# Queries and keys projected straight into transposed form, in a transformer layer whose opening part is rebuilt

## The chip, the cores and the metric

One core of a Trainium2 chip runs the whole layer. The metric is the device time of one execution in microseconds (us). PE is TensorE (matmuls), DVE is VectorE, ACT is ScalarE, POOL is GpSimd, SP is SyncE, which here only issues DMAs.

## The reference, cut to what matters

```python
x, xn = L0_attn_x, _layernorm(x)                    # (8, 1024, 256), float32
q, k, v = heads(xn @ Wq + bq), heads(xn @ Wk + bk), heads(xn @ Wv + bv)   # 16 heads of 16
q = q * cos + rotate_half(q) * sin                  # halves of 8: (-x2, x1)
k = k * cos + rotate_half(k) * sin
att = (q @ k.T + bias[bucket(i - j)]) / 4           # causal, then softmax
y = softmax(att) @ v ;  attn = y @ Wp + bp
# FFN: 16 columns of 64 neurons; a top-1 gate over the columns; gelu; projection; layer norm
out = x + attn + ffn(xn)
```

## The kernel before

The 1024 positions of a batch are cut into four chunks of 256. **The front** of a chunk normalizes x (`stats`, `center`), transposes it on PE (`x_turn`, giving `xn_t`, features on partitions), projects queries and keys (`qk`, begun by `qk_begun`), values (`v`), and the gate (`hidden`, `gate`). Before the change `qk` has `xn_t` as stationary and the weights as moving operand: one bank holds 128 positions x 512 features. DVE empties the bank and adds the bias, POOL rotates (`rot`), PE transposes the result back (`qk_turn`, four 128x128 transposes for 128 positions), ACT takes the bf16 high part out of the bank, DVE the remainder (`left`), ACT and POOL the next two parts (`middle`). The three bf16 parts go to DRAM (`parts_d`) and come back stacked as `stack_q` and `stack_k`, six partial products in one matmul.

**Attention** runs in 32 groups: 8 batches by 4 groups of 4 heads. A group has 40 `score` steps, which I call slots 0 to 39: PE fills one of three ring tiles, DVE adds the near bias (not in slots 12 to 23, which have none), ACT takes the exponential. `pv` multiplies the probabilities with v. The maxima for the next group's softmax come from 40 `row` stages (PE makes a tile, DVE adds the bias and reduces), spread over the plan by `with_rows`, which weighs the stages with the tables `PE_TIME` and `DVE_TIME`. A group also carries one chunk's front, five chunks ahead (`LEAD`), and one chunk's FFN (`neurons`, `columns`).

All engines walk the same list of stages in order; each does its share of a stage, after waiting on semaphores. `BESIDE` says which stages stand behind which slot:

```python
          11: [('qk_begun', 0), ('qk', 0)],
          15: [('qk_begun', 1)],
          16: [('qk', 1)],
          17: [('hidden', None)],
          23: [('qk_turn', 0)],
          25: [('left', 0), ('middle', 0)],
          30: [('qk_turn', 1)],
```

`prologue()` is the list ahead of the first group: fronts of five chunks (g = -5 to -1), the first FFN pieces and the first group's rows. `shift_turn`, a transpose of the negated maxima, ends the prologue and each group's plan. 27 of the 32 groups carry a front.

Of the kernel before, what the change touches and what calls it, by code (L numbers as in the profile page):

```python
# [53 lines left out]
F32 = mybir.dt.float32  # L54
# [4 lines left out]
P = 128  # L59
B, T, C = 8, 1024, 256  # L60
H, D = 16, 16
# [34 lines left out]
SETUP = 2  # L96
# [14 lines left out]
ROW_AT = {row: at for at, row in enumerate(ALL_ROWS)}  # L111
FIRST_LATE = (0, LATE[0])
PV_AFTER = 8
# [27 lines left out]
          23: [('qk_turn', 0)],  # L141
# [4 lines left out]
          30: [('qk_turn', 1)],  # L146
# [10 lines left out]
FIRST = ["stats", "center", "x_turn", "qk_begun 0", "qk 0", "qk_begun 1", "qk 1", "v 0", "v 1", "hidden", "gate"]  # L157
# [3 lines left out]
FINAL = [stage for stage in BETWEEN if stage.split()[0] not in ("next", "later")]  # L161
# [4 lines left out]
FRONT = {"x_turn", "qk_begun", "qk", "v", "hidden", "gate", "choose", "tie", "qk_turn", "left", "middle"}  # L166
# [4 lines left out]
BANKED = {"x_turn", "qk", "v", "gate", "qk_turn", "mask_turn", "o_turn", "shift_turn",  # L171
# [3 lines left out]
           "project_begun": 9, "hidden": 9, "qk_turn": 4, "mask_turn": 2, "o_turn": 4, "y_turn": 4,  # L175
           "project": 9}
DVE_TIME = {"score": 2, "center": 7, "qk": 6, "v": 5, "gate": 1, "choose": 3, "tie": 4, "choice": 3,
# [32 lines left out]
class Order:  # L210
# [7 lines left out]
    def add(self, stage, g, arg=None):  # L218
        needs = self.used.get(NEEDS.get(stage))
        if stage in ("left", "middle"):  # L220
            needs = self.used["qk_turn", arg]
# [59 lines left out]
def prologue():  # L281
# [14 lines left out]

    for stage in FIRST:
        add(stage, -LEAD)
        if stage == "x_turn":
            o.add("stats", -4)  # L300
    between(-5, {})
    between(-4, {"middle 1": [("load_q", -2, None), ("load_k", -2, None)],
                 "next hidden": [("skip", -2, None)]})
    pieces = [[(stage, -2, arg) for stage, arg in NEURONS[k:k + N_PIECES]] for k in range(0, len(NEURONS), N_PIECES)]
    between(-3, {**dict(zip(("next x_turn", "next qk 0", "next qk 1", "next v 1"), pieces)),
                 "middle 1": [("load_q", -1, None), ("load_k", -1, None)], "next gate": [("rest_in", -1, None)]})
    early = len(EARLY) * GH
    rows = [[("row", -1, row) for row in ALL_ROWS[k:k + 2]] for k in range(0, early, 2)]
    between(-2, {**dict(zip(("choose", "left 0", "middle 0", "next qk 1", "next v 1", "next gate"), rows)),
                 "middle 1": [("load", -2, None), ("load_v", -2, None)]})  # L310
    plan = [(stage, int(arg[0]) if arg else None) for stage, *arg in map(str.split, FINAL) if stage not in FRONT_BEHIND]
    plan += [("y2_stats", None), ("ffn_in", None), ("load", None), ("widen", None), ("finish", None)]
    plan += [("skip", None), ("load_v", None), ("stats", None)] + NEURONS + [("center", None)]
    for stage, arg in [("columns", k) for k in range(C_PIECES)]:
        o.add(stage, -1, arg)
    done = early
    for at, (stage, arg) in enumerate(plan):
        o.add(stage, 0 if stage in FRONT_AHEAD else -1, arg)
        upto = early + (len(ALL_ROWS) - early) * (at + 1) // len(plan)
        for row in ALL_ROWS[done:upto]:  # L320
            o.add("row", -1, row)
        done = upto
    o.add("shift", -1)
    o.add("shift_turn", -1)
# [3 lines left out]
def layer_kernel(nc, a, out):  # L328
    ctx = ExitStack()
    with ctx:  # L330
# [16 lines left out]
        sheared_d = nc.dram_tensor("sheared_d", (2, H, P, SHEAR), F32, kind="Internal").ap()  # L347
# [10 lines left out]
        b_qkv = sb("b_qkv", [P, 3 * C])  # L358
# [8 lines left out]
        rotary = sb("rotary", [P, NT, 3, D // 2])  # L367
# [23 lines left out]
        qk = sb("qk", [P, CT, 2 * C])  # L391
        rot = sb("rot", [P, CT, 2 * C])
        parts = [sb(f"part{i}", [P, 2 * KC, CH], BF16) for i in range(3)]
        left = sb("left", [P, 2 * KC, P])
# [33 lines left out]
        probs = sb("probs", [P, PROBS, GH, HALF])  # L428
        o_sb = sb("o_sb", [P, HALF])
# [10 lines left out]

        weights_in = sem("weights_in")
        columns_in = sem("columns_in")
# [26 lines left out]
        rest_ready = sem("rest_ready")  # L469
        rope_step = sem("rope_step")  # L470
# [3 lines left out]
        mid_ready = sem("mid_ready")  # L474
        lo_ready = sem("lo_ready")
# [81 lines left out]

        block = ctx.enter_context(nc.Block())
# [3 lines left out]
        def _(sp):  # L562
# [7 lines left out]
            def load_x(fb, c):  # L570
# [5 lines left out]
            first_in = [  # L576
                (ident[:, :], a["ident"]), (rank[:, :], every(a["rank"], E)),
                (rotary[:, :, :, :], a["rotary"]),
                (w_qkv[:, :, 0:C], a["Wq"].rearrange("(k p) n -> p k n", p=P)),
# [15 lines left out]
            with nc.allow_non_contiguous_dma(reason="one bias per partition, once"):  # L595
                for dst, src in first_in:
                    sp.dma_start(dst, src).then_inc(weights_in, 16)
# [38 lines left out]
            def body(stages, b, bank_n, ring_n):  # L636
                for stage, g, arg, banks, rings, needs in stages:
# [49 lines left out]
                    elif stage == "x_turn":  # L687
# [4 lines left out]
                        if not isinstance(n, int) or n + 2 < B * NC:  # L692
                            load_x(*((fb, c + 2) if c + 2 < NC else (fb + 1, c + 2 - NC)))
# [762 lines left out]
```

## Time and profile before

| | before |
|---|---|
| median of 3 runs | 2019.31 us (2018.33 to 2022.06) |
| the profiled execution: its own time | 2020.97 us |
| its span, first to last instruction | 2019.2 us |
| PE busy | 1838.5 us, 91% |
| DVE busy | 1602.9 us, 79% |
| ACT busy | 1112.2 us, 55% |
| POOL busy | 647.7 us, 32% |

The busy times overlap; the engine with the largest share is not by that alone the bound, since each stretch of the program has its own. Matmuls are pipelined: where a row of the timeline starts before the row ahead has ended, the distance between the starts is what the work costs PE. Each float32 matmul of the program is two PE instructions in the trace, except a transpose, which is one.

### The profile page before, as it was taken

The page shows a single profiled execution, that of the slowest core. Times are in us where ns is not written, and L with a number is a line of the kernel's source. Part 1 is how long each engine was busy: PE and PEld are TensorE (multiplying, and loading weights), DVE is VectorE, ACT ScalarE, POOL GpSimd, SP SyncE. Part 2 cuts the span into 40 slices and gives each one's busy share as a digit, 9 for nine tenths or more (in the row PEclk, how much of TensorE's full clock was granted, in tenths as well). Part 3 has the DMA queues.
Part 4 walks back from the last instruction along what each step waited for, and adds up shares of the span by engine and source line. Part 5 has one row for each costly group of instructions (what it writes and reads, how often), then busy time and mean ns, then how long its engine had stood idle before and what let it go on. Part 6 is the DMA issues. An engine that isn't in the chain of part 4 may idle for free.

```text
span 2019.2 us, 34843 instructions
## 1 busy us (share of the span) xinstructions
PE 1838.5 (91%) x10854; PEld 1022.5 (51%) x10854; DVE 1602.9 (79%) x5475; ACT 1112.2 (55%) x2146; POOL 647.7 (32%) x848
## 2 busy tenths in 40 slices
PE   4778999999999999999999999999999999999977
PEld 1445555555555545555555555555445555545433
DVE  2467888888888888888888888888888888778783
ACT  2324555665555566655566655555665555655544
POOL 5742223333322333332233333223333323311110
PEclk9789999999999999999999999999999999999997
DMA  8741322332233322333223322333223332222101
GB/s 223 217 124 58 90 81 70 116 97 77 82 90 102 91 89 82 93 93 105 69 83 116 94 81 83 90 99 94 89 81 94 92 100 67 80 85 69 59 12 48
DMA packets 216963, 184.97 MB, mean 92 GB/s; under 512 B 61931, under 2 KB 196475, under 8 KB 216780
## 3 DMA queue, kind: packets, MB, share of 16 engines
q1 hardware_dynamic: 216780, 182.75, 30.5%
q8 instruction: 88, 1.44, 0.3%
q14 instruction: 95, 0.78, 0.1%
HBM read 115.23 MB, written 72.94 MB: 93 GB/s over the span
## 4 chain that ended last, share of the span: by engine, by line
PE 64%; DVE 21%; issue 5%; ACT 5%; DMA 2%; SPq 2%; POOL 1%; DVEq 0%; ACTq 0%; POOLq 0%
PE o_bank L1069 11%; PE rows L1085 11%; PE scores L1052 9%; PE bank L1155 9%; PE scores L1144 8%; PE bank L1098 7%; DVE maxima L1242 4%; DVE scores L1216 4%; PE bank L1173 3%; ACT probs L937 3%; DVE rows L1237 2%; PE scores L1146 2%; DVE left L1351 1%; PE scores L1106 1%; DMA x<-in_x_dram 1%
## 5 line engine op out<-in xcount | busy, mean ns | idle before, releaser
L937 ACT ACTIVATE probs<-scores 128x512 f32<-128x512 f32 (+1 forms) x1280 | 672.5, 555 | 552.2 <-DVE scores L1216 313.1
L1242 DVE TENSOR_REDUCE maxima<-rows 128x1 f32<-128x384 f32 (+4 forms) x896 | 479.6, 551 | 174.2 <-PE rows L1085 173.3
L1052 PE MATMUL scores<-stack_q,stack_k 99*128 99x512 bf16 (+3 forms) x1536 | 436.0, 333 | 76.2 <-ACT probs L937 69.1
L1085 PE MATMUL rows<-stack_k,stack_q 96*128 96x256 bf16 (+3 forms) x2048 | 462.2, 292 | 14.7 <-DVE maxima L1242 4.5
L1237 DVE CUSTOM_DVE_ANT_0 rows<-rows,near_rows 128x256 f32<-128x256 f32 (+1 forms) x1024 | 393.9, 431 | 45.3 <-PE rows L1085 42.5
L1085 PEld LDWEIGHTS rows<-stack_k,stack_q 96*128 96x128 bf16 x2048 | 176.4, 98 | 356.0 <-issue 129.8
L1216 DVE TENSOR_TENSOR scores<-scores,near_cols 128x256 f32<-128x256 f32 x768 | 323.9, 432 | 18.3 <-PE scores L1052 17.5
L1069 PE MATMUL o_bank<-probs,v_aug 128*32 128x512 f32 (+3 forms) x3072 | 318.9, 503 | 2.8 <-ACT probs L937 2.8
L1155 PE MATMUL bank<-w_proj,act_t 128*128 128x256 f32 x1024 | 256.2, 383 | 23.1 <-DVE y L1272 23.1
L1144 PE MATMUL scores<-again,w_cols 128*128 128x256 f32 x1024 | 274.0, 390 | 0.0
L1052 PEld LDWEIGHTS scores<-stack_q,stack_k 99*128 99x128 bf16 x1536 | 142.3, 98 | 233.1 <-ACT probs L937 161.6
L997 ACT ACTIVATE act_t<-scores,b_cols 128x256 f32<-128x256 f32 x256 | 107.3, 470 | 206.9 <-PE scores L1146 206.6
L1098 PE MATMUL bank<-w_qkv,kept 128*128 128x512 f32 (+1 forms) x496 | 204.5, 518 | 10.2 <-DVE qk L1298 9.9
L1155 PEld LDWEIGHTS bank<-w_proj,act_t 128*128 128x128 f32 x1024 | 187.2, 190 | 52.3 <-DVE y L1272 31.5
L1144 PEld LDWEIGHTS scores<-again,w_cols 128*128 128x128 f32 x1024 | 183.1, 192 | 28.6 <-issue 4.7
L869 POOL TENSOR_TENSOR part<-left,part 128x512 bf16<-128x512 f32 x64 | 74.1, 1157 | 291.2 <-ACT part L980 291.1
L1237 DVE DVE_READ_ACCUMULATOR2_ANT maxima<- 128x1 f32 x1024 | 144.3, 141 | 0.0
L885 POOL TENSOR_SCALAR norm<-moments 128x2 f32<-128x2 f32 x32 | 7.2, 225 | 381.1 <-issue 380.4
L794 POOL TENSOR_SCALAR norm<-moments 128x2 f32<-128x2 f32 x32 | 7.0, 218 | 374.5 <-issue 370.8
L1069 PEld LDWEIGHTS o_bank<-probs,v_aug 128*32 128x32 f32 x3072 | 67.4, 109 | 93.0 <-issue 52.5
L1098 PEld LDWEIGHTS bank<-w_qkv,kept 128*128 128x128 f32 x496 | 87.9, 195 | 40.4 <-issue 16.7
L855 POOL TENSOR_TENSOR rot<-qk,rot 128x512 f32<-128x512 f32 x64 | 98.8, 1543 | 5.0
(112 smaller groups left out, 2001.4 us busy)
## 6 DMA issues: line engine op xcount, KB each, us to landing
parts_d<-part SPq DMA_DIRECT2D x96, 256.0 KB, 2.3
stack_q<-parts_d SPq DMA_DIRECT2D x384, 64.0 KB, 2.9
stack_k<-parts_d SPq DMA_DIRECT2D x384, 64.0 KB, 2.7
kept_d<-kept SPq DMA_DIRECT2D x31, 512.0 KB, 2.9
again<-kept_d SPq DMA_DIRECT2D x31, 512.0 KB, 3.5
x<-in_x_dram SPq DMA_DIRECT2D x32, 256.0 KB, 3.4
v_d<-v SPq DMA_DIRECT2D x32, 256.0 KB, 2.4
rest<-in_x_dram SPq DMA_DIRECT2D x32, 256.0 KB, 4.3
```

Source lines behind the costliest of these rows:

```text
L855: pool.tensor_tensor(r4, qk[:, t, :].rearrange("p (g h d) -> p g h d", h=GH, d=D), r4, ALU.add) \
L937: act.activation(probs[:, (g * NS + s) % PROBS, h, 0:width], ring[(rings + ring_n[1]) % RING][:, 0:width], ACT.Exp, scale=float(D) ** -0.5 ...
L997: ins = act.activation(act_t[:, mm, :], ring[(rings + ring_n[1]) % RING][:, m * CH:(m + 1) * CH], ACT.Gelu, bias=b_cols[:, mm:mm + 1])
L1052: ins = pe.matmul(ring[(rings + ring_n[1]) % RING][:, c0:c0 + w], stack_k[g % 2][:, h, kb * P:(kb + 1) * P], stack_q[g % 2][:, h, q0:q0 + ...
L1069: ins = pe.matmul(o_bank[32 * h:32 * h + 32, HALF - w:HALF], v_aug[g % 2][:, kb, h, :], probs[:, (g * NS + s) % PROBS, h, c0:c0 + w], star ...
L1085: ins = pe.matmul(tile[:, at:at + k1 - k0], stack_q[ag % 2][0:STACK, h, qb * P:(qb + 1) * P], stack_k[ag % 2][0:STACK, h, k0:k1], start=Tr ...
L1098: ins = pe.matmul(bank[:, 0:cols.stop - cols.start], normed(g)[1][:, k, arg * P:(arg + 1) * P], w_qkv[:, k, cols], start=(k == 0), stop=(k ...
L1144: pe.matmul(dst, w_cols[:, k, mm * P:(mm + 1) * P], ffn_t[:, k, :], start=(k == 0), stop=False)
L1155: ins = pe.matmul(bank[:, t * C:(t + 1) * C], act_t[:, m, t * P:(t + 1) * P], w_proj[:, m, :], start=(m == 0), stop=(m == EM - 1))
L1216: dve.tensor_tensor(tile[:, 0:2 * P], tile[:, 0:2 * P], near, ALU.add))
L1237: ins = dve.tensor_tensor_reduce(tile[:, at:at + w], tile[:, at:at + w], near_rows[:, ag * GH + h, 2 * P - w:2 * P], 1.0, LOWEST, ALU.add, ...
L1242: ins = dve.tensor_reduce(maxima[:, part, m:m + n], tile[:, at:at + n * w].rearrange("p (n w) -> p n w", w=w), AX.X, ALU.max)
```

## The change

Queries and keys are projected with the weights as stationary and `xn_t` as moving operand, so they leave PE transposed. The weight columns are sorted first (`sort_weights`), so that one 128-partition tile holds the first halves of all 16 heads and a second one the second halves. ACT empties the bank and adds the bias, now one number per partition. The rotation then works across the two tiles, with cos and sin of each position in a table `turns` of the same layout, loaded by DMA per chunk (256 KB). `qk_turn` is gone; `cast` (ACT) takes the bf16 high part from SBUF, and `left` reads only SBUF. Each index of `qk`, `cast`, `left` and `middle` now means queries (0) or keys (1) of all 256 positions, not a half of the positions. In the prologue DVE rotates the keys (`turn 1`) and POOL the queries; in the groups POOL rotates both.

The prologue is rebuilt: loads are in five lists, x first; setup loads are issued from ACT's queue; the shear table in DRAM has 32 rows for 128 (1.5 MB for 6 MB written); the near biases come in 16 pieces, of which the last 12 follow the fourth chunk; FFN weights are loaded chunk by chunk; the angle tables are made by 16 PE transposes; all neurons of a first FFN chunk follow the fourth front, beside rows; `load_part` loads stacks for one chunk.

```diff
-          23: [('qk_turn', 0)],
+          23: [('cast', 0)],
-BETWEEN = ["next center", "choose", "next x_turn", "qk_turn 0", "left 0", "middle 0", "later stats", "tie",
-           "next qk_begun 0", "next qk 0", "qk_turn 1", "left 1", "choice", "middle 1", "next qk_begun 1", "next qk 1",
-           "mask_turn", "next v 0", "next v 1", "next hidden", "next gate"]
+BETWEEN = ["next center", "cast 0", "left 0", "choose", "cast 1", "left 1", "next x_turn", "middle 0", "later stats", "tie",
+           "middle 1", "next qk_begun 0", "next qk 0", "choice", "next qk_begun 1", "next qk 1", "next v 0",
+           "next turn 1", "next v 1", "next hidden", "mask_turn", "next gate"]
-DVE_TIME = {"score": 2, "center": 7, "qk": 6, "v": 5, "gate": 1, "choose": 3, "tie": 4, "choice": 3,
+DVE_TIME = {"score": 2, "center": 7, "v": 5, "gate": 1, "choose": 3, "tie": 4, "choice": 3,
...
+    between(-5, {"next gate": [("skip", -2, None)]})
+    between(-4, {"next v 1": [("load_q", -2, None), ("load_k", -2, None)]})
+    between(-3, {"next v 1": [("load_part", -2, 2)]})
...
+    spread(each(-2, "cast 0, left 0, middle 0, cast 1, left 1, middle 1") + [("load_part", -2, 3)], [])
+    spread(neurons[0] + each(-1, "center"), rows[0])
+    spread(each(-2, "choose, load_v") + each(-1, "x_turn, qk_begun 0, qk 0") + each(-2, "tie")
+           + each(-1, "qk_begun 1, qk 1") + each(-2, "choice") + each(-1, "v 0, v 1, load_q, load_k, rest_in")
+           + each(-2, "mask_turn") + each(-1, "hidden, gate"), rows[1])
+    spread(columns + each(-1, "choose, cast 0, left 0, middle 0, y2_stats, ffn_in, cast 1, left 1, middle 1, tie, "
+                          "load, skip, widen, load_v") + [("stats", 0, None)] + neurons[1][:4], rows[2])
+    spread([("shift", -1, None)] + neurons[1][4:] + each(-1, "finish, shift_turn") + [("center", 0, None)], [])
...
+        def by_sin(n, r):
+            return [(rot[:, r, s, :], qk[:, r, 1 - s, :], turns[:, n % 2, 1, :], ALU.mult) for s in range(KC)]
+        def by_cos(n, r):
+            cos = turns[:, n % 2, 0, :].rearrange("p (o t) -> p o t", o=1).to_broadcast((P, KC, CH))
+            return qk[:, r], qk[:, r], cos, ALU.mult
+        def added(r):
+            return [(rot[:, r, s, :], qk[:, r, s, :], rot[:, r, s, :], op) for s, op in enumerate((ALU.subtract, ALU.add))]
...
+                        if arg == NC - 1:
+                            load_near(0, near_cols, 0, GH, near_in)
+                            load_near(1, near_rows, GH, H, near_in)
+                            load_near(0, near_cols, GH, H, near_in)
...
@@ ScalarE
+                    elif stage == "qk":
+                        act.wait_ge(bank_filled[i], use + 1)
+                        wait(act, lo_ready, n * KC + (arg + 1 - KC))
+                        for s in range(KC):
+                            ins = act.activation(qk[:, arg, s, :], bank[:, s * CH:(s + 1) * CH], ACT.Identity,
+                                                 bias=b_qk[:, arg * KC + s:arg * KC + s + 1])
+                        ins.then_inc(bank_drained[i], 1)
+                    elif stage == "cast":
+                        rotated(act, n, arg)
+                        act.activation(parts[0][:, KC * arg:KC * arg + KC, :], rot[:, arg], ACT.Copy).then_inc(hi_ready, 1)
...
@@ TensorE
+                            half = 0 if stage == "qk_begun" else 1
+                            cols = (arg * KC + half) * P
+                            for k in range(KC):
+                                ins = pe.matmul(bank[:, half * CH:(half + 1) * CH], w_qkv[:, k, cols:cols + P],
+                                                normed(g)[1][:, k, :], start=(k == 0), stop=(k == KC - 1))
-                    elif stage == "qk_turn":
-                        pe.wait_ge(rot_ready, n * CT + (arg + 1))
-                        for q in range(2 * KC):
-                            ins = pe.transpose(bank[:, q * P:(q + 1) * P], rot[:, arg, q * P:(q + 1) * P],
-                                               ident[:, :])
...
@@ VectorE
-                    elif stage == "qk":
-                        dve.tensor_tensor(qk[:, arg, :], bank[:, :], b_qkv[:, 0:2 * C], ALU.add) \
-                            .then_inc(bank_drained[i], 1)
+                    elif stage == "turn":
+                        for operands in by_sin(n, 1):
+                            ins = dve.tensor_tensor(*operands)
+                        dve.tensor_tensor(*by_cos(n, 1)).then_inc(turn_step, 1)
+                        for operands in added(1):
+                            ins = dve.tensor_tensor(*operands)
...
-                        dve.tensor_tensor(left[:, :, :], bank[:, :].rearrange("p (q n) -> p q n", n=P),
-                                          parts[0][:, :, arg * P:(arg + 1) * P], ALU.subtract) \
+                        dve.tensor_tensor(qk[:, arg], rot[:, arg], parts[0][:, KC * arg:KC * arg + KC, :], ALU.subtract) \
```

First place: PE in a group, from slot 20 on. `bank<-w_gate` is the gate, `o_sb` the `o_turn`, `ident,rot` is `qk_turn 0`, `scores` are score steps and `rows` the row stages. Before:

```order
L1112 MATMUL bank<-w_gate,hid_t 128x16 x2
L1162 MATMUL bank<-ident,o_sb 128x128 x4
L1052 MATMUL scores<-stack_q,stack_k 128x512 x2
L1085 MATMUL rows<-stack_k,stack_q 128x256 x2
L1118 MATMUL bank<-ident,rot 128x128 x4
L1052 MATMUL scores<-stack_q,stack_k 128x512
L1085 MATMUL rows<-stack_k,stack_q 128x384
L1069 MATMUL o_bank<-probs,v_aug 32x512 x4
```

The same place of the changed kernel:

```order
L1243 MATMUL bank<-w_gate,hid_t 128x16 x2
L1287 MATMUL bank<-ident,o_sb 128x128 x4
L1168 MATMUL scores<-stack_q,stack_k 128x512 x2
L1206 MATMUL rows<-stack_k,stack_q 128x384
L1168 MATMUL scores<-stack_q,stack_k 128x512
L1185 MATMUL o_bank<-probs,v_aug 32x512 x4
```

The four transposes are gone, and the rows have come about one place forward.

Second place: ACT in a group, slots 12 to 23 (`probs` are the exponentials, `o_sb` is `o_out`, `hid_t` the gelu of `hidden`, `part<-bank` the high part behind `qk_turn 0`). Before:

```order
L937 ACTIVATE probs<-scores 128x384 x3
L937 ACTIVATE probs<-scores 128x512 x5
L945 ACTIVATE o_sb<-o_bank 128x512
L937 ACTIVATE probs<-scores 128x512
L956 ACT_TABLE_LOAD
L956 ACTIVATE hid_t<-scores,b_hid 128x256
L937 ACT_TABLE_LOAD
L937 ACTIVATE probs<-scores 128x512 x4
L961 ACTIVATE gate_th<-gate_in 128x32
L937 ACTIVATE probs<-scores 128x512 x2
L971 ACTIVATE part<-bank 128x4x128
```

The same place of the changed kernel:

```order
L1037 ACTIVATE probs<-scores 128x384 x3
L1075 ACTIVATE qk<-bank,b_qk 128x256 x2
L1037 ACTIVATE probs<-scores 128x512 x5
L1045 ACTIVATE o_sb<-o_bank 128x512
L1075 ACTIVATE qk<-bank,b_qk 128x256 x2
L1037 ACTIVATE probs<-scores 128x512
L1058 ACT_TABLE_LOAD
L1058 ACTIVATE hid_t<-scores,b_hid 128x256
L1037 ACT_TABLE_LOAD
```

Two pairs of activations have come in, one between slots 11 and 12, the other between slots 16 and 17, ahead of the two table loads around `hidden`.

## Rows read from the trace of the kernel before

**Rows 1.** Busy time in stretches: stretch, its length, engines' busy us, PEclk, DMA share, GB/s.

```profile
0.00:166.00 166.00, 106.46 (x373) 59.53 (x374) 74.87 (x231) 43.03 (x80) 86.95 (x115) 0.85 0.62 174
400.00:800.00 400.00, 377.22 (x2291) 212.10 (x2294) 339.40 (x1167) 236.72 (x456) 139.55 (x182) 1.00 0.29 88
```

**Rows 2.** The instructions of one line, the transposes of `shift_turn`.

```profile
L1128 PE MATMUL bank<-ident_b,shift_p x32: 219/219/228, 165.7 to 1966.3; 128*96 128x128 bf16 x32
```

**Rows 3.** Timeline of PE in one group: start, us, instruction, count, [idle before].

```profile
423.89 1.02 PE L1098 MATMUL bank<-w_qkv,kept 128*128 128x512 f32 x2
...
424.75 0.38 PE L1052 MATMUL scores<-stack_q,stack_k 99*128 99x512 bf16 x1
...
425.14 1.03 PE L1106 MATMUL scores<-kept,w_hid 128*128 128x256 f32 x4
...
429.52 0.39 PE L1052 MATMUL scores<-stack_q,stack_k 99*128 99x512 bf16 x1
...
431.24 0.60 PE L1118 MATMUL bank<-ident,rot 128*128 128x128 f32 x4
431.68 0.38 PE L1052 MATMUL scores<-stack_q,stack_k 99*128 99x512 bf16 x1
```

**Rows 4.** Timeline of ACT in the same group.

```profile
414.78 0.66 ACT L950 ACTIVATE kept<-bank 128x256 f32<-128x256 f32 x2
...
423.80 0.60 ACT L945 ACTIVATE o_sb<-o_bank 128x512 f32<-128x512 f32 x1 [0.22 <-PE o_bank L1069]
425.17 0.60 ACT L937 ACTIVATE probs<-scores 128x512 f32<-128x512 f32 x1 [0.77 <-PE scores L1052]
...
428.87 2.06 ACT L937 ACTIVATE probs<-scores 128x512 f32<-128x512 f32 x4
...
433.91 0.60 ACT L937 ACTIVATE probs<-scores 128x512 f32<-128x512 f32 x1 [0.63 <-DVE scores L1214]
...
451.91 0.84 ACT L997 ACTIVATE act_t<-scores,b_cols 128x256 f32<-128x256 f32 x2
```

**Rows 5.** Timeline of POOL in the same group.

```profile
435.83 1.15 POOL L869 TENSOR_TENSOR part<-left,part 128x512 bf16<-128x512 f32 x1 [2.74 <-ACT part L980]
445.59 1.16 POOL L869 TENSOR_TENSOR part<-left,part 128x512 bf16<-128x512 f32 x1 [8.61 <-ACT part L980]
```

**Rows 6.** Timeline of DVE in the same group.

```profile
434.40 0.68 DVE L1351 TENSOR_TENSOR left<-bank,part 128x512 f32<-128x512 f32 x1
...
441.55 0.69 DVE L1351 TENSOR_TENSOR left<-bank,part 128x512 f32<-128x512 f32 x1
```

**Rows 7.** Groups of instructions by line: busy us, mean ns, idle before.

```profile
L1298 DVE TENSOR_TENSOR qk<-bank,b_qkv 128x512 f32<-128x512 f32 x64 | 44.0, 687 | 30.5 <-PE bank L1098 30.5
```

**Rows 8.** Timeline of PE in the prologue.

```profile
24.32 1.09 PE L1092 MATMUL bank<-ident,again 128*128 128x128 f32 x4 [3.55 <-DVE again L1291]
...
55.72 3.78 PE L1098 MATMUL bank<-w_qkv,kept 128*128 128x512 f32 x4 [8.63 <-DVE qk L1298]
...
66.30 0.63 PE L1092 MATMUL bank<-ident,kept 128*128 128x128 f32 x4 [1.81 <-DVE kept L1291]
...
78.20 0.59 PE L1112 MATMUL bank<-w_gate,hid_t 128*128 128x16 f32 x4 [0.66 <-ACT hid_t L956]
...
158.80 1.03 PE L1144 MATMUL scores<-again,w_cols 128*128 128x256 f32 x4
```

**Rows 9.** Costliest groups of the page: the row stages on DVE.

```profile
L1242 DVE TENSOR_REDUCE maxima<-rows 128x1 f32<-128x384 f32 (+4 forms) x896 | 479.6, 551 | 174.2 <-PE rows L1085 173.3
L1237 DVE CUSTOM_DVE_ANT_0 rows<-rows,near_rows 128x256 f32<-128x256 f32 (+1 forms) x1024 | 393.9, 431 | 45.3 <-PE rows L1085 42.5
L1237 DVE DVE_READ_ACCUMULATOR2_ANT maxima<- 128x1 f32 x1024 | 144.3, 141 | 0.0
```

**Rows 10.** Timeline of DVE in the prologue.

```profile
53.50 0.75 DVE L1278 BATCH_NORM_STATS2 stats<-x 128x6 f32<-128x256 f32 x2 [9.21 <-DMA x<-in_x_dram]
...
70.07 0.86 DVE L1324 TENSOR_TENSOR tied<-logits,top 128x32 f32<-128x32 f32 x1
```

More of the change, by code:

```diff
@@ L219, in add @@
         needs = self.used.get(NEEDS.get(stage))
-        if stage in ("left", "middle"):
-            needs = self.used["qk_turn", arg]
+        if stage == "turn":
+            needs = self.used["qk", arg]
         if stage == "gate":
@@ L295, in between, with spread, each @@
                 o.add(stage, at, arg)
+    def spread(stages, rows):
+        done = 0
+        for at, (stage, g, arg) in enumerate(stages):
+            o.add(stage, g, arg)
+            upto = len(rows) * (at + 1) // len(stages)
+            for row in rows[done:upto]:
+                o.add("row", -1, row)
+            done = upto
+    def each(g, text):
+        return [(stage, g, int(arg[0]) if arg else None) for stage, *arg in map(str.split, text.split(", "))]
     for stage in FIRST:
@@ L300, in prologue @@
             o.add("stats", -4)
[L301 to L323, printed above, removed]
@@ L324, in prologue @@
-    o.add("shift_turn", -1)
+    between(-5, {"next gate": [("skip", -2, None)]})
+    between(-4, {"next v 1": [("load_q", -2, None), ("load_k", -2, None)]})
+    between(-3, {"next v 1": [("load_part", -2, 2)]})
+    early, last = GH * len(EARLY), GH * len(LAST)
+    rows = FIRST_ROWS[:early], FIRST_ROWS[early:-last], FIRST_ROWS[-last:]
+    neurons = [[(stage, g, arg) for stage, arg in NEURONS] for g in (-2, -1)]
+    columns = [("columns", -1, k) for k in range(C_PIECES)]
+    spread(each(-2, "cast 0, left 0, middle 0, cast 1, left 1, middle 1") + [("load_part", -2, 3)], [])
@@ L610, in _ @@
+            load_x(0, 0)
+            with nc.allow_non_contiguous_dma(reason="one bias per partition, once"):
+                for dst, src in qk_weights:
+                    sp.dma_start(dst, src).then_inc(qk_weights_in, 16)
+            load_x(0, 1)
+            with nc.allow_non_contiguous_dma(reason="one bias per partition, once"):
+                for dst, src in first_weights:
+                    sp.dma_start(dst, src).then_inc(weights_in, 16)
             sp.sem_inc(result_out[0], 16)
@@ new lines, in load_late, with load_near @@
+            def load_late(first, last):
+                with nc.allow_non_contiguous_dma(reason="one bias per partition, once"):
+                    for dst, src in late_weights[first:last]:
+                        sp.dma_start(dst, src).then_inc(columns_in, 16)
+            def load_near(r, near, first, last, landed):
+                for p in range(0, P, SHEARED):
+                    sp.dma_start(near[p:p + SHEARED, first:last, :],
+                                 bass.AP(sheared_d.tensor, (r * H + first) * SHEARED * SHEAR + P - r - p,
+                                         [[SHEAR - 1, SHEARED], [SHEARED * SHEAR, last - first], [1, 2 * P]])) \
+                        .then_inc(landed, 16)
@@ L857, in body @@
+                        for operands in added(arg):
+                            ins = pool.tensor_tensor(*operands)
+                        ins.then_inc(rot_ready, 1)
                     elif stage == "rest_in":
@@ L1232, in body @@
                             alone(dve)
[L1233 removed]
+                        for kind, qb, c0, *far in ROW_TILES[k][1]:
                             m = h * NT + qb
```

354 lines of the change are left out of this document (220 added, 134 removed).

## The prediction, on record before the run

> **What bounds the kernel now.** I read the stretches first, then where groups end, then one group's timeline engine by engine. The first 166 us are unlike the rest: PE is busy 106.46 us of them, POOL 86.95, DVE 74.87, at a granted PE clock of 0.85; no engine is full. Later PE is busy 377.22 us of 400 at full clock and DVE 339.40 [rows 1]. `shift_turn` first comes at 165.7 us, which ends the prologue, and last at 1966.3 us [rows 2]: 31 groups of 58.1 us lie between, and a tail of 53 us. So there are two sums, one for the prologue, which waits, and one for the groups, which PE bounds.
>
> In a group, the reader is to see the starts on PE. The two instructions of a 512-wide matmul at 423.89 are followed by a score at 424.75: 0.86 us for them. The four transposes at 431.24 are followed at 431.68: 0.44 us, not the 0.60 of the row [rows 3]. PE has hardly a gap, but it waits on the ring in places: ACT's exponentials are queued at 428.87 behind the two table loads around `hidden`, the first of the four ends about 429.47, and PE's score starts at 429.52 [rows 3, 4].
>
> **The groups, part by part.**
>
> PE loses two `qk_turn` per front: 2 x 0.44 = 0.88 us. The projection keeps its cost. Before, it is 512 columns twice (1.02 us as shown); now it is 256 columns four times, and the four 256-wide instructions of `hidden` show 1.03 us [rows 3]. Twice as many weight loads are needed, as many per column as `hidden` has, so its row includes that.
>
> ACT gains two pairs of activations, 128x256 from PSUM with a bias. No such pair is in the trace; bounds are the pair of copies, 0.66 us, and the pair of gelus, which has a per-partition bias too, 0.84 us [rows 4]. I take 0.84 us, since the form is the same. The first pair stands behind slot 11. There ACT next waits for a score anyway, and I cost it at nothing; without that cover it would be 0.84. The second stands behind slot 16 and ahead of slot 17. Its matmuls end at 423.89 + 1.02 = 424.91. ACT is free at 423.80 + 0.60 = 424.40, so the pair runs from 424.95 to 425.79, and the exponential that began at 425.17 begins 0.62 us late. Behind it stand both table loads, the gelu and four exponentials, which have no gap until the 0.63 us before 433.91 [rows 4]; and PE's scores wait for them. So PE is later by up to 0.62 us. The gap of 0.63 then takes up ACT's delay. The transposes of slot 23 lie in the same stretch, so of their 0.44 us nothing may be seen, and those of slot 30 give theirs. Per front: 0.88 - 0.62 = 0.26 us.
>
> DVE loses two bias adds of 0.687 us, 1.37 us per front, for which it waited another 30.5 us in all [rows 7]. DVE is not the bound of the whole group, but between slots 24 and 39 it sets when the exponentials come. I give this 0.1 us per front (nothing to 0.5). With it the groups give 0.36 us per front, x 27 fronts = about 9 us. Bounds: with none of ACT's delay seen by PE 0.88 x 27 = 24 us gained; with both pairs of 0.84 wholly on PE's path (1.68 - 0.88) x 27 = 22 us lost; the first pair's cover makes the latter far off, and I use 11 lost for the range.
>
> `left` now has two SBUF operands. DVE's add of 128x32 at 70.07, both operands in SBUF, took 0.86 us while POOL was rotating, against 0.69 for sixteen times as many elements from PSUM at 441.55 [rows 6, 10]. So such an operation can be held by POOL for up to one POOL instruction. At the two `left`, 434.40 and 441.55 [rows 6], POOL is idle: its next instruction starts at 435.83 after 2.74 us of nothing, that is from 433.09, and the next but one at 445.59 after 8.61 us of nothing [rows 5]. I cost it at nothing. With the cover gone (rotation 1.3 us later) it would be up to 1.16 us per front [rows 5].
>
> The Trainium skill, "SBUF — State Buffer", section "SBUF: two separate sides", says that DVE with two SBUF inputs and a GpSimd operation that reads SBUF exclude each other for a whole instruction. By it each `left` that meets a rotation waits, and the time would be that of the rival below; by the trace's idle POOL it is the sum above.
>
> SP issues one more DMA of 256 KB per front; the queue's share is 0.29 [rows 1], so nothing.
>
> **The prologue.** Three things hold it now. DVE waits 9.21 us for an x that lay behind the shear's DMAs [rows 10], and PE's next projection starts only at 55.72 after 8.63 us idle [rows 8]. POOL rotates 512 features for both halves, one after the other. And most of the rows come last.
>
> I build the new one up. The first transposes are at 24.32 [rows 8]; PE now needs six small loads but makes angle tables (16 transposes, four times the 1.09 of four transposes at this clock [rows 8]), so I put them at 21 us. A front without waits took PE from 66.30 to 78.20 + 0.59 = 12.5 us [rows 8]. The rotation of keys on DVE meets POOL's (the hold above), but it is off the path from `qk` to `hidden` for the most part. Four fronts: 21 + 4 x 12.5 = 71 us. From there DVE has the rows: (479.6 + 393.9 + 144.3) / 32 = 31.8 us [rows 9]. The rest of DVE's work was 74.87 - 31.8 = 43 us for five fronts and the first FFN [rows 1, 9], 8.6 us per front; the fifth front and the FFN's part are put at 11 us. That makes 114 us. The last four neurons stages and `shift_turn` follow, 4 x 1.03 [rows 8] and the short bf16 part, 6 us: 120. Waits: I add 10 us, since one FFN chunk (`again`) is now read behind 12 near-bias DMAs of 3.5 MB, and PE stands at the neurons until it is there; an estimate from the 9.21 us that x waited in the same way [rows 10]. So `shift_turn` at 130 us for 165.7, 36 us less. Bounds: no waits and shorter fronts, 116 (50 less); twice the waits and 14 us per front, 146 (20 less). The tail changes nothing.
>
> **Sum.** 36 + 9 = 45 us off the profiled span of 2019.2 us. That execution took 2020.97 us, 1.7 more than the median of 2019.31; I take the change off the median: 1974 us.
>
> **The rivals.**
> *All of PE's saving is kept and the prologue has next to no waits.* For it: ACT is idle for 0.77 us before the exponential of slot 17 [rows 4], and DVE's relief shortens the exponentials' waits. Against it: the exponentials behind the table loads have no gap. 24 + 48 = 72 us: 1947. Chance 20%.
> *ACT takes the place of the transposes.* Each front loses on ACT what it gains on PE; only the prologue pays: 2019 - 36 = 1983, to 1994 if 11 us are lost. Chance 20%.
> *The new prologue waits on its DMAs.* The near biases, 3.5 MB behind the fourth chunk, push back stacks, v and the FFN chunk as the shear did x. The price is another 9 to 20 us in the prologue: about 1995 to 2005. Chance 8%.
> *`left` is held by POOL.* If POOL's rotation, which follows a DMA, ends 1.3 us later or more, each `left` waits about 1.2 us in the stretch where DVE sets the pace; 27 x 2 x 1.16 = 63 us lost against 45 gained: 2037, slower. It decides from 0.83 us per `left`. The idle of 8.61 us speaks against it for the second `left`. Chance 2%.
> *The change doesn't do what it says.* The transposes are gone from PE's order, so this is out, save that planner shifts could move rows into DVE's full stretch; within 0.2% of before, 1%.
>
> **How the numbers follow.** The forecast of 1974 (about 1960 to 1983) has a chance of 49%. The range takes its terms' bounds: 50 + 24 gives 1945, 20 - 0 gives 1999; with the rivals at both ends I take 1944 to 2000. A difference below 0.2%, 4 us, is about what a measurement of this kernel can't tell from none. Faster by more: 49 + 20 + 20 + 8 = 97%; within: 1%; slower: 2%.
>
> **What the new profile would show.** `shift_turn` first near 130 us (right between 116 and 146). From it to the last, 31 groups of 57.8 us, 9 us less in all. No transposes of `rot`. In slots 16 to 21, the pair of activations at 0.84 us or less and the exponential of slot 17 about 0.6 us later against PE's `hidden`. `left` at 0.6 to 0.7 us. A `left` well over 0.7, PE idle before scores grown by more than 20 us, or a DMA as releaser of 10 us in the prologue would each show a step wrong.

## The result, and the profile after

The changed kernel took 2011.66 us (median of 7 runs) against 2019.31 before; the ratio is 0.9953, interval 0.9936 to 0.997. It is faster by 0.5%, and 38 us slower than forecast, outside the range. The profiled execution took 2011.66 us too, with a span of 2009.8.

The stretches of the changed kernel, with the columns of [rows 1]: first the prologue up to its own end, then two stretches inside it, then the same 400 us of groups.

```profile
0.00:142.00 142.00, 100.82 (x391) 68.13 (x391) 80.65 (x251) 52.09 (x104) 71.22 (x98) 0.83 0.72 189
20.00:40.00 20.00, 15.34 (x49) 11.60 (x50) 9.70 (x29) 7.06 (x15) 10.91 (x16) 0.67 0.61 191
50.00:70.00 20.00, 15.61 (x50) 11.94 (x51) 12.14 (x40) 10.40 (x22) 13.08 (x18) 0.69 0.63 170
400.00:800.00 400.00, 369.49 (x2253) 214.69 (x2252) 324.88 (x1119) 241.37 (x474) 134.69 (x190) 1.00 0.31 91
```

In the last row PE is busy 7.7 us less and DVE 14.5 us less than in [rows 1], and yet these 400 us hold less of the program: the work was taken off, and waits came in its place. Where they came is told by `shift_turn`, which [rows 2] shows from 165.7 to 1966.3:

```profile
L1253 PE MATMUL bank<-ident_b,shift_p x32: 219/219/310, 141.1 to 1957.9; 128*96 128x128 bf16 x32
```

The prologue is 24.6 us shorter (165.7 - 141.1); `e3_both`, `e5_turn_23` and `e6_turn_30` below share one prologue, and their first `shift_turn` came at 143.6, 143.5 and 148.1 us, so a single profile tells this to some 4 or 5 us. The 31 groups between the first and the last take 1816.8 us for 1800.6, so they *lose* 16.2. The tail is 1.0 shorter: 24.6 - 16.2 + 1.0 = 9.4 us of span. Taken group by group, from ACT's copy of one `shift_turn` result to the next, the loss stands in one kind. The groups come in turns of four kinds, by the FFN work that they carry; the two with `y_turn` and `project` have medians of 61.09 and 61.06 us for 60.05 and 59.67 before, the two other kinds 57.84 and 57.98 for 58.11 and 57.83.

The waits of PE, over the whole run (what waited, for whom: us in all, times, longest). The first was 69.1 us in 123 times before; the one on `like` did not exist:

```profile
PE scores L1168 <- ACT probs L1037: 97.5, 159, 1.8
PE rows L1206 <- DVE maxima L1375: 10.6, 20, 1.8
PE bank L1243 <- DVE like L1455: 8.3, 4, 2.8
PE scores L1269 <- DMA b_cols<-in_b_cols_dram: 3.7, 1, 3.7
```

Now one such group of the changed kernel, from 315.53 to 376.62, at slots 28 to 31: DVE, then ACT (start, us, instruction, count, [idle before]).

```profile
353.03 0.42 DVE L1353 TENSOR_TENSOR scores<-scores,near_cols 128x256 f32<-128x256 f32 x1
353.50 0.69 DVE L1534 TENSOR_TENSOR result<-bank,result 128x512 f32<-128x512 f32 x1
354.11 0.42 DVE L1375 CUSTOM_DVE_ANT_0 rows<-rows,near_rows 128x256 f32<-128x256 f32 x1
...
354.83 0.79 DVE L1353 TENSOR_TENSOR scores<-scores,near_cols 128x256 f32<-128x256 f32 x2
356.48 0.69 DVE L1497 TENSOR_TENSOR qk<-rot,part 128x512 f32<-128x512 f32 x1 [0.85 <-ACT part L1082]
```

```profile
353.48 0.60 ACT L1037 ACTIVATE probs<-scores 128x512 f32<-128x512 f32 x1 [1.59 <-DVE scores L1353]
355.33 0.60 ACT L1037 ACTIVATE probs<-scores 128x512 f32<-128x512 f32 x1 [1.25 <-DVE scores L1353]
355.82 0.62 ACT L1082 ACTIVATE part<-rot 128x512 bf16<-128x512 f32 x1
357.55 0.49 ACT L1037 ACTIVATE probs<-scores 128x384 f32<-128x384 f32 x1 [0.61 <-DVE scores L1353]
```

The same place of the kernel before, DVE and then ACT:

```profile
378.83 0.69 DVE L1389 TENSOR_TENSOR result<-bank,result 128x512 f32<-128x512 f32 x1
379.44 0.42 DVE L1216 TENSOR_TENSOR scores<-scores,near_cols 128x256 f32<-128x256 f32 x1
379.77 0.42 DVE L1237 CUSTOM_DVE_ANT_0 rows<-rows,near_rows 128x256 f32<-128x256 f32 x1
```

```profile
379.89 0.60 ACT L937 ACTIVATE probs<-scores 128x512 f32<-128x512 f32 x1 [0.48 <-DVE scores L1216]
```

Before, the bias of score 29 (379.44) follows the result's addition at once, and the exponential waits 0.48 us. In the changed kernel DVE works, after the result's addition at 353.50, on a near `row` (two pieces, 0.72 us) before the bias of score 29. So exponential 29 starts at 355.33 after 1.25 us of nothing. `cast 1` stands behind exponential 29 in ACT's order, DVE's `left 1` waits 0.85 us for `cast 1`, and the biases of the next scores stand behind `left 1`. One row in another place thus holds ScalarE and then VectorE itself. Nothing in the diff's stages asks for it: `with_rows` weighs the stages by `PE_TIME` and `DVE_TIME`, and the change took `qk_turn` (4) out of the one and `qk` (6) out of the other.

### The profile page after: what moved, and what is told of

Same layout as the page of the kernel before. It is cut to its first block, busy times and chain, and to the rows that moved or that the text cites. A ratio compares the mean times of both kernels' runs of the same rounds, so it can differ in the third digit from the quotient of the medians.

```text
span 2009.8 us, 34962 instructions
## 1 busy us (share of the span) xinstructions
PE 1813.0 (90%) x10870; PEld 1050.3 (52%) x10870; DVE 1574.7 (78%) x5438; ACT 1153.9 (57%) x2278; POOL 628.9 (31%) x890
## 4 chain that ended last, share of the span: by engine, by line
PE 55%; DVE 27%; ACT 10%; issue 5%; DMA 1%; SPq 1%; DVEq 0%; ACTq 0%; POOL 0%; POOLq 0%
PE o_bank L1185 10%; PE rows L1206 10%; PE scores L1269 9%; PE bank L1280 7%; PE scores L1168 7%; DVE scores L1353 6%; DVE rows L1375 5%; DVE maxima L1380 5%; ACT probs L1037 4%; PE bank L1230 3%; PE bank L1298 3%; PE scores L1271 2%; ACT L1058 2%; PE bank L1224 1%; DVE scores L1355 1%
## 5 line engine op out<-in xcount | busy, mean ns | idle before, releaser
L1380 DVE TENSOR_REDUCE maxima<-rows 128x1 f32<-128x512 f32 (+4 forms) x896 | 479.4, 552 | 225.2 <-PE rows L1206 224.1
L1168 PE MATMUL scores<-stack_q,stack_k 99*128 99x512 bf16 (+3 forms) x1536 | 425.1, 331 | 108.4 <-ACT probs L1037 97.5
L1353 DVE TENSOR_TENSOR scores<-scores,near_cols 128x256 f32<-128x256 f32 x768 | 319.6, 432 | 21.4 <-PE scores L1168 21.1
L957 POOL TENSOR_TENSOR part<-qk,part 128x512 bf16<-128x512 f32 x64 | 74.2, 1159 | 289.5 <-ACT part L1088 289.5
L1230 PE MATMUL bank<-kept,w_qkv 128*128 128x256 f32 x496 | 135.7, 402 | 3.2 <-ACT kept L1050 3.2
L1230 PEld LDWEIGHTS bank<-kept,w_qkv 128*128 128x128 f32 x496 | 93.6, 200 | 20.9 <-issue 6.8
L891 POOL TENSOR_TENSOR y2n<-y2n,gain 128x256 f32<-128x256 f32 x64 | 45.3, 728 | 139.6 <-DVE y2n L1527 139.6
```

The source lines that it names most:

```text
L957: pool.tensor_tensor(parts[2][:, KC * t:KC * t + KC, :], qk[:, t], parts[1][:, KC * t:KC * t + KC, :], ALU.subtract).then_inc(lo_ready, 1)
L1168: ins = pe.matmul(ring[(rings + ring_n[1]) % RING][:, c0:c0 + w], stack_k[g % 2][:, h, kb * P:(kb + 1) * P], stack_q[g % 2][:, h, q0:q0 + ...
L1230: ins = pe.matmul(bank[:, half * CH:(half + 1) * CH], w_qkv[:, k, cols:cols + P], normed(g)[1][:, k, :], start=(k == 0), stop=(k == KC - 1))
L1353: dve.tensor_tensor(tile[:, 0:2 * P], tile[:, 0:2 * P], near, ALU.add))
L1380: ins = dve.tensor_reduce(maxima[:, part, m:m + n], tile[:, c0:c0 + n * w].rearrange("p (n w) -> p n w", w=w), AX.X, ALU.max)
```

## The experiments

Times are medians against the kernel before on the same chip; "the 27 groups" are those with a front, from the first `shift_turn` on, in the profiled execution (1591.5 us before, 1607.2 in the changed kernel). There is one profile of each kernel, and such a sum varies: `e7_busy` has the groups of `e3_both`, and its 27 took 1588.3 us for 1581.2. A difference of less than some 7 us between two sums is therefore not an effect by itself; the medians of the kinds are steadier.

**The rows alone, in both directions.** First the changed kernel with its old weights, and with it the kernel before with the new ones:

```
 # e1_rows, on the changed kernel
-PE_TIME = {"score": 2, "pv": 9, ...      +PE_TIME = {"score": 2, "cast": 4, "pv": 9, ...
-DVE_TIME = {"score": 2, "center": 7, ... +DVE_TIME = {"score": 2, "center": 7, "qk": 6, ...
 # e4_before_rows, on the kernel before: "qk_turn": 4 and "qk": 6 taken out
```

> The changed kernel with the two weights of the planner given back (cast 4 on TensorE, qk 6 on VectorE), so that the score rows stand at the slots where the kernel before had them; nothing else differs. Theory R (the moved rows cost): in a group with y_turn and project the exponentials of scores 29 and 30 come 0.95 us later than before, because a row stands ahead of score 29 on VectorE; that goes here, the such groups fall from 61.1 to 60.2 us and the whole gets 8 to 20 us shorter than the changed kernel, 1992 to 2004. Theory A (ScalarE's two pairs of activations cost, wherever the rows stand): the groups stay at 61.1 and the time within 4 us of 2011.7.

> The kernel before with the same two weights set to nothing (qk 0 on VectorE, qk_turn 0 on TensorE), so that the rows stand as in the changed kernel; nothing else differs. Theory R: the rows ahead of score 29 cost here too: 8 to 20 us slower than 2019.3. Theory A: within 4 us of it.

`e1_rows`: 1999.05 us, ratio 0.9897 (0.9878 to 0.9917), 11 us less than the changed kernel's 0.9953. `e4_before_rows`: 2038.59 us, ratio 1.0087 (1.0073 to 1.0101), 17 us slower than before with nothing but rows moved. The difference stands where the loss stood: the two kinds with projections fall from 61.06 and 61.09 us to 59.80 and 60.18 in `e1_rows`, and rise from 59.67 and 60.05 to 60.83 and 61.14 in `e4_before_rows`. In `e1_rows` the same place of the same group reads, DVE and then ACT:

```profile
359.87 0.69 DVE L1534 TENSOR_TENSOR result<-bank,result 128x512 f32<-128x512 f32 x1
360.47 0.42 DVE L1353 TENSOR_TENSOR scores<-scores,near_cols 128x256 f32<-128x256 f32 x1
360.80 0.42 DVE L1375 CUSTOM_DVE_ANT_0 rows<-rows,near_rows 128x256 f32<-128x256 f32 x1
...
362.08 0.69 DVE L1497 TENSOR_TENSOR qk<-rot,part 128x512 f32<-128x512 f32 x1
```

```profile
360.93 0.60 ACT L1037 ACTIVATE probs<-scores 128x512 f32<-128x512 f32 x1 [0.49 <-DVE scores L1353]
```

The bias of score 29 stands ahead of the row again, exponential 29 waits 0.49 us, `left` not at all. The group takes 60.17 us for 61.09. And `e4_before_rows`, which has no other part of the change, shows the stall itself:

```profile
383.64 0.60 ACT L937 ACTIVATE probs<-scores 128x512 f32<-128x512 f32 x1 [1.25 <-DVE scores L1216]
384.76 0.69 DVE L1351 TENSOR_TENSOR left<-bank,part 128x512 f32<-128x512 f32 x1 [0.82 <-ACT part L971]
```

The cause is shown both ways. What is left of the change in `e1_rows`' 27 groups can't be told from nothing: 1594.6 us for 1591.5, in the longest of its five executions (2008.32 us).

**Who empties the bank.** VectorE in one addition, for both banks or for the second alone:

```
 # e2_dve_empties, e3_both (with e1_rows' weights); e8_second_dve: only where arg == 1, with the weights
-act.activation(qk[:, arg, s, :], bank[:, s * CH:(s + 1) * CH], ACT.Identity, bias=b_qk[...])   # s = 0, 1
+dve.tensor_tensor(qk[:, arg], bank[:, :] as (P, 2, CH), b_qk[:, 2 * arg:2 * arg + 2] over CH, ALU.add)
```

> The changed kernel, but VectorE adds the bias and empties both banks of queries and keys in one instruction of 512 columns each (some 0.69 us, 1.4 per front), and ScalarE's four activations per front are gone; the rows stand as in the changed kernel. Theory A: the exponential of slot 17, 0.86 us later than before in group 4, comes back to its place, and the groups lose 0.3 to 0.9 us each: 1985 to 2002 us. Theory R: the second loss at slots 29 to 31 stays and VectorE gets fuller: within 5 us of 2011.7, or slower.

> Both edits together: VectorE empties the banks, rows where the kernel before had them. What is left of the change in the 31 groups is then the four transposes taken off TensorE (0.88 us per front), the casts read from SBUF and the rotation's layout. If the change lost its gain to ScalarE and the rows, this is the fastest: 57.2 to 57.7 us per group, 1965 to 1985 us. If the groups' 0.5 us come from something else (the rotation, clock, the casts), it stays above 2000.

> e1_rows with only the second bank of a front (the keys, slot 16) emptied by VectorE with one addition of 0.69 us; ScalarE keeps the first pair (slot 11). If the second pair on ScalarE, between the exponentials of slots 16 and 17, is what delays the groups (0.62 us forecast, 0.86 us seen in group 4), this has all of e3_both's gain over e1_rows or more: 1988 to 1995 us. If the first pair costs as much, it lies half way between e1_rows and e3_both (2.0 to 2.6 us above e3_both) or above.

`e2_dve_empties`: 2000.51 us, ratio 0.99 (0.9883 to 0.9917): with the rows left where the change put them, taking both pairs off ScalarE gives 11 us. `e3_both`: 1995.05 us, 0.9866 (0.9849 to 0.9883), 27 groups in 1581.2 us. That is 10 us above what was expected of it: its 31 groups take 57.80 us on average, above the 57.2 to 57.7, so VectorE and the rows together were not all; what is missing is under the transposes, below. `e8_second_dve`: 1990.21 us, 0.9833 (0.9813 to 0.9853), 27 groups in 1581.8 us, the same as with both. So the first pair on ScalarE costs nothing, as forecast, and the second costs all: 1594.6 - 1581.8 = 12.8 us, 0.47 per front. The ratios of the whole times, 0.9897 and 0.9833, differ by as much (13 us), and the medians of the four kinds by 0.15 to 0.52. ACT of `e1_rows` in the group from 499.74, then of `e8_second_dve` in the one from 492.95:

```profile
524.03 0.84 ACT L1075 ACTIVATE qk<-bank,b_qk 128x256 f32<-128x256 f32 x2 [0.43 <-PE bank L1230]
524.76 0.60 ACT L1037 ACTIVATE probs<-scores 128x512 f32<-128x512 f32 x1
525.37 1.28 ACT L1058 ACT_TABLE_LOAD   x1
```

```profile
517.49 0.60 ACT L1037 ACTIVATE probs<-scores 128x512 f32<-128x512 f32 x1 [0.87 <-PE scores L1168]
518.10 1.28 ACT L1058 ACT_TABLE_LOAD   x1
```

Counted from the group's start the exponential of slot 17 comes at 25.02 us in the one and at 24.54 in the other. DVE does the same work in 0.69 us, in a place where nothing waits for DVE.

**What the transposes were worth.** Four idle transposes of a constant, read by nobody, put back at either slot:

```
 # e5_turn_23: 23: [('spare', 0), ('cast', 0)]; e6_turn_30: 30: [('spare', 1), ('cast', 1)], on e3_both
 # e12_turns_back: both, on e1_rows
+elif stage == "spare":
+    for q in range(4):
+        pe.transpose(bank[:, q * P:(q + 1) * P], w_cols[:, 0, q * P:(q + 1) * P], ident[:, :])
```

> e3_both with four idle transposes of 128 columns (0.60 us of TensorE, of a constant, read by nobody) put back per front at slot 23, where the kernel before turned queries and keys the first time. In e3_both the score there came 0.44 us sooner than before. If the first transposes were on the path: 0.4 us in each of the 27 groups with a front, 10 to 13 us slower than e3_both (about 2006). If transposes were hidden wherever they stood and e3_both's gain has another source: within 3 us of e3_both.

> e3_both with the same four idle transposes put back at slot 30, where the second turning stood. Before and in e3_both alike VectorE is busy there without a gap (near rows, result adds and left, slots 28 to 35), and TensorE waits 0.36 us for an exponential right after it in e3_both. Theory: these 0.60 us were hidden behind VectorE and cost 0 to 0.1 us per group, within 3 us of e3_both (about 1994). Rival (every transpose is on the path, as the forecast had it): 0.4 us per group, 10 to 12 us slower.

> e1_rows (ScalarE empties both banks, rows where they stood before) with both sets of four idle transposes put back per front, at slots 23 and 30: 0.88 us of TensorE per front by the forecast's measure. Theory: with ScalarE's second pair in place the exponentials of slots 17 to 25 are late anyway and hide the first set, and VectorE hides the second, so the transposes are worth nothing in this kernel: 0 to 0.15 us per front, within 4 us of e1_rows (ratio 0.9897), with medians of 59.8 and 60.2 us in the groups with projections. Rival, the forecast's sum (0.88 us saved, then 0.62 lost to ScalarE, as separate terms): they cost 0.4 us per front at slot 23 as in e5, or all 0.88: 10 to 24 us slower, ratio 0.995 to 1.002.

`e5_turn_23`: 1999.9 us, ratio 0.988 (0.9862 to 0.9898). Against `e3_both` the intervals overlap, so the totals alone settle nothing; the 27 groups take 1589.0 us, 7.7 more, which is hardly above what such sums vary by, but three of the four kinds have medians 0.42 to 0.44 us above (the fourth, 0.18 below). `e6_turn_30`: 1991.38 us, 0.9841 (0.9819 to 0.9863), 27 groups in 1582.3 us, 0.04 per front, and the medians of the kinds with projections are those of `e3_both` within 0.01: nothing. `e12_turns_back`: 2014.83 us, 0.9965 (0.9951 to 0.9979), 0.68% or 14 us above `e1_rows` with intervals that don't meet; 27 groups 10.4 us longer, medians 0.44 to 0.66 up. My theory there, that ScalarE's delay covers the set at slot 23, fell: the set costs its 0.44 us beside the delay, as three of the four medians show. The two add up: against the kernel before, which has these rows and real transposes at both slots, the 27 groups take 13 us more, the price of ScalarE's second pair once again. Why slot 30 is free shows on PE, in `e6_turn_30` and then in `e3_both`:

```profile
533.32 0.39 PE L1158 MATMUL scores<-stack_q,stack_k 99*128 99x512 bf16 x1
533.55 0.60 PE L1281 MATMUL bank<-ident,w_cols 128*128 128x128 f32 x4
533.99 0.38 PE L1196 MATMUL rows<-stack_k,stack_q 96*128 96x256 bf16 x2
534.21 0.72 PE L1158 MATMUL scores<-stack_q,stack_k 99*128 99x512 bf16 x2
```

```profile
530.53 0.38 PE L1158 MATMUL scores<-stack_q,stack_k 99*128 99x512 bf16 x1
531.27 0.34 PE L1158 MATMUL scores<-stack_q,stack_k 99*128 99x384 bf16 x1 [0.36 <-ACT probs L1037]
```

Without the transposes PE is early and waits 0.36 us for an exponential, which itself waits for DVE's biases.

**The prologue.** Idle matmuls where TensorE waits in the four fronts (`e7_busy` on `e3_both`), the late loads one front sooner (`e9_bias_early` on `e8_second_dve`), both (`e10_busy_early`, on `e8_second_dve` too), and GpSimd rotating the keys too (`e11_pool_turns`, on `e8_second_dve`):

```
+FILLERS = {("gate", None): 4, ("x_turn", None): 2, ("qk_begun", 0): 1}   # ahead of that stage, g < -1
+    pe.matmul(row_ring[1][:, 0:CH], ident, ident twice over, start=True, stop=True)
 # e9_bias_early
-if g < -2: load_late(g + LEAD, g + LEAD + 1 if g < -3 else LATE_LOADS)
+if g < -3: load_late(g + LEAD, g + LEAD + 1 if g < -4 else LATE_LOADS)
 # e11_pool_turns: FIRST and BETWEEN without "turn 1", GpSimd's qk without its skip for the prologue's keys
```

> e3_both with idle matmuls (256 columns, read by nobody) in the prologue's four fronts where TensorE waits: four ahead of gate, two ahead of x_turn, one after it. Theory C (the fronts are long because the granted clock is 0.66 to 0.71 there and that comes from the waits): the clock rises above 0.8, the 16 records of query and key matmuls fall from 5.7 to 6.6 us to 4.2 to 5.0, the fronts from 14.6 to 15.6 us to 13 to 14 and the first shift_turn comes 3 to 7 us sooner, 1988 to 1992 us. Rival: the clock in the prologue doesn't follow from those waits; the fillers then change nothing or add up to 5 us.

> e8_second_dve with the last four late loads (w_proj, w_out, b_cols among them) issued one front sooner in the prologue; nothing else. In the changed kernel the first neurons wait 3.73 us for b_cols, after all fronts. If that wait sets what follows (center, rows, x_turn), shift_turn comes 2 to 4 us sooner: 1986 to 1989 us. If the wait is filled from elsewhere (the parts' DMAs for the rows end last there), within 1.5 us of e8_second_dve (1990.2).

> e9_bias_early with the idle matmuls of e7_busy in the four fronts. In e7_busy the granted clock was 1.00 there, the last gate came 5.6 us sooner, and the neurons then waited 6.88 us for b_cols. With that load sooner the saving should reach shift_turn: first one at 133 to 137 us instead of 140.0, the whole 1980 to 1986 us. Rival: the later parts of the prologue wait for other DMAs (again, the parts): shift_turn stays at 139 to 141.

> e8_second_dve with GpSimd rotating the keys too in the prologue, as in the groups, where the changed kernel lets VectorE do it (3.4 to 4.3 us a front). TensorE waits 1.7 to 3.3 us for VectorE before gate in each front. If that hand-over to VectorE pays nothing (VectorE is what gate waits for, GpSimd has room), fronts get 1 to 2 us shorter and the time 2 to 6 us less. If GpSimd's second rotation (some 4.3 us behind the first) delays the casts and the parts of the fourth front, the rows start later: 2 to 6 us more than 1990.2.

PE of the changed kernel, in the first two fronts:

```profile
19.86 1.08 PE L1213 MATMUL bank<-ident,again 128*128 128x128 f32 x4 [3.46 <-DVE again L1429]
21.73 6.14 PE L1230 MATMUL bank<-again,w_qkv 128*128 128x256 f32 x16 [0.79 <-issue]
...
32.85 0.59 PE L1243 MATMUL bank<-w_gate,hid_t 128*128 128x16 f32 x4 [2.00 <-DVE like L1455]
34.46 1.09 PE L1213 MATMUL bank<-ident,kept 128*128 128x128 f32 x4 [1.02 <-DVE kept L1429]
36.39 5.65 PE L1230 MATMUL bank<-kept,w_qkv 128*128 128x256 f32 x16 [0.84 <-ACT kept L1050]
```

And `e7_busy`: the matmuls of the first two fronts, and the stretches that answer to the two above.

```profile
21.86 3.69 PE L1225 MATMUL bank<-again,w_qkv 128*128 128x256 f32 x16
34.11 3.69 PE L1225 MATMUL bank<-kept,w_qkv 128*128 128x256 f32 x16 [0.41 <-ACT kept L1051]
```

```profile
20.00:40.00 20.00, 18.16 (x81) 14.19 (x80) 13.25 (x37) 8.17 (x14) 12.80 (x19) 1.00 0.72 211
50.00:70.00 20.00, 18.17 (x85) 14.19 (x84) 17.98 (x40) 9.76 (x17) 16.11 (x22) 1.00 0.76 215
```

With PE kept busy the granted clock is 1.00 (2.4 GHz) for 0.67 and 0.69 (a mean of stretches at 1.2 and at 2.4 GHz), and the same matmuls take 3.69 us for 6.14 and 5.65. In `e3_both`, which differs by the idle matmuls alone, they are 0.68 and 0.67, and 5.97 and 5.55 us. The last gate came at 71.5 us instead of 77.1 in `e3_both`. The whole, 1992.43 us (0.9854, 0.9833 to 0.9875), gained nothing that can be told from `e3_both`, for the neurons behind it then waited 6.88 us for `b_cols`. `e9_bias_early` alone, 1986.79 us (0.9832, 0.9817 to 0.9847), is no better than `e8_second_dve` (0.9833) either: the neurons start 4 us sooner, and the next chunk's meet a transfer instead.

```profile
127.19 2.08 PE L1269 MATMUL scores<-again,w_cols 128*128 128x256 f32 x4 [1.95 <-DMA again<-kept_d]
129.81 1.91 PE L1269 MATMUL scores<-again,w_cols 128*128 128x256 f32 x4
131.98 2.08 PE L1269 MATMUL scores<-again,w_cols 128*128 128x256 f32 x4
```

These three and the next (1.59) stand against 1.92, 1.75, 1.13 and 1.03 in `e8_second_dve`: the four take 1.8 us longer together. The granted clock was 0.50 from 131 to 135 us, for 0.56 in `e8_second_dve`, and 0.92 for 1.00 from 135 to 140; that the wait of 1.95 us kept it down is the likely reading, and was not tried by itself. The first `shift_turn` comes at 141.7 us for 142.8, no difference that one profile can tell. Only both edits together pay: `e10_busy_early` has its first `shift_turn` at 133.8 us for 141.7 in `e9_bias_early`, and takes 1980.8 us, ratio 0.9801 (0.9786 to 0.9816). It is the fastest here, 40 us under the kernel before. Its stretches that answer to the two above:

```profile
20.00:40.00 20.00, 18.36 (x79) 14.13 (x78) 11.85 (x33) 9.48 (x18) 12.45 (x18) 0.92 0.69 197
50.00:70.00 20.00, 18.59 (x86) 14.59 (x86) 14.42 (x39) 11.70 (x21) 15.80 (x21) 0.99 0.96 268
```

`e11_pool_turns`, 1990.43 us (0.985, 0.9835 to 0.9866), can't be told from `e8_second_dve`; in its profile PE's waits before gate shrink to 0.44 us from the second front on, those before `x_turn` grow from 1.02 to 1.5 to 2.1, one of 3.78 us for ScalarE comes in before the fourth projection, and the prologue ends 2.8 us later. The choice between VectorE and GpSimd there decides nothing that these runs can tell.

## Why the prediction was wrong, point by point

The sum was 36 us from the prologue and 9 from the groups. In the profiles it was 24.6 gained, and 16.2 lost.

- *The rows.* The step that failed is the last rival, where "planner shifts could move rows into DVE's full stretch" was named and given 1%, within 0.2% of before, with no price. The sum had the moved rows at nothing. The runs give the price: 11 us in the changed kernel (`e1_rows`; 12.6 by the 27 groups), 17 in the one before (`e4_before_rows`). It is the largest single item of the 36 us between forecast and span; the two next are the per-front terms (9) and the prologue's fronts (7.5). It could have been read beforehand: the order of DVE's instructions in the changed kernel has the row ahead of score 29's bias, and [rows 4] shows an exponential nearby that already waits 0.63 us for DVE.
- *"2 x 0.44 = 0.88 us" of transposes.* Only the first set was worth its 0.44, at slot 23 (`e5_turn_23`, `e12_turns_back`); the one at slot 30 was worth 0.04 (`e6_turn_30`). The forecast had them the other way round, the first hidden behind ScalarE and the second kept. A saving on PE counts only where PE sets the pace; around slot 30 DVE does.
- *"The second stands behind slot 16 and ahead of slot 17", 0.62 us.* Right in place and kind, a little large: 0.47 per front. The first pair at nothing was right. The row of 0.84 us was the pair's own, 0.84 in the trace. The Trainium skill, "ScalarE: Activation LUTs", section "What ACT_TABLE_LOAD costs", says that a bias read from a pointer lengthens an activation by about 93 ns; the trace agrees, with a mean of 472 ns for these against 383 for the plain copies of the same size. So per front 0.44 + 0.04 - 0.47 is nothing, where 0.26 was forecast. The 0.1 for DVE's relief is not seen: `e8_second_dve` has one addition less on DVE per front than `e3_both`, and its 27 groups take as long.
- *`left` at nothing.* Right: 0.70 us on average in 64 times, and its idle time (16.5 us in all) is spent on the cast. The hold by GpSimd exists in the prologue, where both rotate: DVE's 128x512 product there took 1.10 us in three fronts and 0.69 in the one that came after GpSimd's product and sums had ended. The Trainium skill, "SBUF — State Buffer", section "SBUF: two separate sides", has such a VectorE instruction wait while a GpSimd one that reads SBUF runs; the rows agree in kind, and the size was 0.4 us a time.
- *"Four fronts: 21 + 4 x 12.5 = 71 us."* The first `x_turn` came at 19.86, better than 21. The first three fronts took 14.6 to 15.6 us from `x_turn` to `x_turn`, and the fourth ended at 78.5. The 12.5 was read from a front of [rows 8], which had a granted clock of 0.86 from 66.30 to 78.80 us and was not without waits (0.36 to 0.66 us, three times), and was carried over as if the clock came with it; the stretches of the new ones show 0.67 and 0.69. With the clock kept up (`e10_busy_early`) they end at 72.2, so the clock is some 6 of the 7.5 us. The keys' rotation on DVE was not off the path either: in the second front it runs from 43.53 to 47.8 us ahead of `v 1`, and PE waits for `like` behind it before every `gate`, 8.3 us in the four fronts. From the end of the fronts to `shift_turn` it took 62.6 us for the 59 modelled; the first of its waits is `b_cols`, 3.73 us, not the `again` that I had named.
- *The remainder.* 25.2 us of the groups' miss less 12.6 for the rows (27 groups, profile) and 9 for the per-front terms leaves some 3.6, less than such sums vary by. In the changed kernel three groups take 1.3, 1.6 and 2.5 us more than the median of their kind, where before none took over 0.9 more; in the one of 2.5 (736 to 740 us) the granted clock was 0.58 after a PE wait of 1.84 us. That this is the cause of all of them was not tried, nor which part of the rebuilt prologue gave the 24.6 us.

## What to carry to other kernels

When an edit removes a stage from a planner's tables, diff the resulting order before costing the edit: moved fillers can cost more than the edit gives. Price a saving on an engine by the place, by who paces that stretch, and not by its busy time. A duration read from a trace carries its clock with it; a new schedule with waits in it needs the price at the lower clock as one of its bounds.

## What was not expected of the hardware

Idle matmuls that nobody reads made the prologue shorter: 8 us at the first `shift_turn` between `e9_bias_early` and `e10_busy_early`, at a granted clock of 0.92 and 0.99 in the stretches that had 0.67 and 0.69 in the changed kernel. The Trainium skill, "TensorE: Matmul & The Clock Gate", section "HAM oscillation — how this bites in real kernels", describes matmuls that run slow again after each wait on a transfer; here waits of 0.8 to 2.8 us on VectorE and ScalarE went with the lower clock. Against a clock that is 0.67 for some other reason than the waits stands `e7_busy`, where nothing but the idle matmuls was added to `e3_both`.
